# Layer 0 of a four-layer graph kernel sums x as two float32r halves, with POOL copying the adjacency

## The diff under test

Layer 0's x is kept as two float32r parts of 128 columns, with two columns of ones beside them, 258 columns in all. VectorE makes the upper part with two operations for each six blocks, POOL the lower part with a subtraction. The adjacency stays bf16 in its two buffers, from which it is stored as before; POOL copies it to float32r in five pieces of ten blocks (nine in the last) into three buffers, and the sums read those. The sums start five places later. One of two additions for each group's sum goes. In layer 2 the lower part is likewise made by POOL. The one-hot buffers and the tables have their own tensors now, some over a tile (oh) that POOL sets to zero again between layers 0 and 1, and layer 1's VectorE waits for that.

```diff
+    FIFTH = -(-NB // 5)
+    FIFTHS = [min(FIFTH, NB - FIFTH * k) for k in range(5)]
...
-            at1 = sb("at1", [P, NB * SL], BF, c=l2)
-            rests = sb("rests", [P, 2, CB * P], c=l2)
...
+            xhl = sb("xhl", [P, NB, 258], FR, c=halves0)
+            adj0 = sb("adj0", [P, 3, FIFTH * SL], FR, c=halves0)
+            atb = sb("atb", [P, 2, NB * SL], BF, c=halves0)
+            hotU = sb("hotU", [P, NU, P], BF, c=halves0)
+            hotV = sb("hotV", [P, NU, 352], BF, c=halves0)
+            over0 = sb("over0", [P, CB * P], c=halves0)
...
-            over = sb("over", [P, 2, CB * P], c=halves2)
+            over2 = sb("over2", [P, CB * P], c=halves2)
...
+            def split_hi(e, c, rows, hl, u, s_split):
+
                 b = slice(CB * c, min(CB * c + CB, NB))
-                return b, rests[:, c % 2, 0:(b.stop - b.start) * P].rearrange("p (b f) -> p b f", f=P)
-
-            def codes(e, d, s):
+                y, hi, u = rows[:, b, 0:128], hl[:, b, 0:128], u[:, 0:(b.stop - b.start) * P].rearrange(
+                    "p (b f) -> p b f", f=P)
+                if c:
+                    e.wait_ge(s_split, 2 * c)
+                e.scalar_tensor_tensor(out=u, in0=y, scalar=SPLIT, in1=y, op0=ALU.mult, op1=ALU.subtract).then_inc(s_split, 1)
+                e.wait_ge(s_split, 2 * c + 1)
+                e.scalar_tensor_tensor(out=hi, in0=y, scalar=SPLIT, in1=u, op0=ALU.mult, op1=ALU.subtract).then_inc(s_split, 1)
+
+            def split_lo(e, c, rows, hl, s_split, s_lo):
+                b = slice(CB * c, min(CB * c + CB, NB))
+                e.wait_ge(s_split, 2 * c + 2)
+                e.tensor_tensor(hl[:, b, 128:256], rows[:, b, 0:128], hl[:, b, 0:128].bitcast(F32), ALU.subtract).then_inc(
+                    s_lo, 1)
...
+            def buffer_free(e, s):
+
+                if s >= 2:
+                    e.wait_ge(s_full0, 5 * (s - 1))
+                    e.wait_ge(s_store0[s % 2], 16 * (s // 2))
...
+            LAG0 = 5
...
+                GT + LAG0, (8, 14, 20, 26, 32, 33, 34, 35, 36, 42, 48, 54, 60, 62), GT, 64)
...
+            def pool0(e):
+
+                e.wait_ge(s_x, 16)
+                for c in range(NCB):
+                    split_lo(e, c, xs, xhl, s_split0, s_lo0)
+                for u in range(5 * NS):
+                    s, k = u // 5, u % 5
+                    if k == 0:
+                        counted(e, s)
+                    if u >= 3:
+                        e.wait_ge(s_sum0, u - 2)
+                    n = FIFTHS[k] * SL
+                    e.tensor_copy(adj0[:, u % 3, 0:n], atb[:, s % 2, FIFTH * SL * k:FIFTH * SL * k + n]).then_inc(s_full0, 1)
+                e.wait_ge(s_ptab, 16 * NB)
+                for p in range(2):
+                    e.wait_ge(s_store0[p], 16 * len(range(p, NS, 2)))
+                e.memset(oh[:, :, :], 0.0).then_inc(s_clear0, 1)
+
             def sync0(e):
                 for s in range(NS):
-                    e.wait_ge(d0.count, END[s] + 1)
-                    if s == NS - 1 and END[s] - GT * s + 1 < GT:
-                        e.wait_ge(d0.blank, 1)
-                    e.dma_start(atab[s * P:(s + 1) * P, :], AT[s % 2].rearrange("p b c -> p (b c)")).then_inc(
-                        s_store0[s % 2], 16)
+                    counted(e, s)
+                    e.dma_start(atab[s * P:(s + 1) * P, :], atb[:, s % 2, :]).then_inc(s_store0[s % 2], 16)
 
             def vector0(e):
                 e.wait_ge(s_src, 16)
                 e.wait_ge(s_mid, 3)
                 e.wait_ge(s_prep_v, 30)
-                e.memset(ysp[:, :, 384:386], 1.0).then_inc(s_ones0, 1)
+                e.memset(xhl[:, :, 256:258].bitcast(F32), 1.0).then_inc(s_ones0, 1)
                 for q in range(N0):
-                    dense_hots(e, d0, q)
-                    dense_split_v(e, d0, q, x0)
-                    dense_blank(e, d0, q)
+                    source_hots(e, q)
+                    if q % 2 == 0 and q // 2 < NCB:
+                        if q == 0:
+                            e.wait_ge(s_x, 16)
+                        split_hi(e, q // 2, xs, xhl, over0, s_split0)
+                    if q == NT and END[NS - 1] - GT * (NS - 1) + 1 < GT:
+                        n = END[NS - 1] - GT * (NS - 1) + 1
+                        buffer_free(e, NS - 1)
+                        e.memset(AT[(NS - 1) % 2][:, :, S * n:SL], 0.0).then_inc(s_blank0, 1)
                     if q - 1 in KEEPS0:
-                        thirds_added(e, d0, KEEPS0[q - 1])
+                        s = KEEPS0[q - 1]
+                        h = held[0:SL, s % ND, 128:256]
+                        e.wait_ge(s_low0, s + 1)
+                        e.tensor_tensor(h, SUM[s % 2][0:SL, 0:128], h, ALU.add).then_inc(s_kept0, 1)
                     if q in NODES0:
-                        node_hots(e, NODES0[q], d0.node, d0.add, ND, B1[max(0, NODES0[q] - ND)] + 1)
+                        node_hots(e, NODES0[q], s_node0, s_add0, ND, B1[max(0, NODES0[q] - ND)] + 1)
                     for b, k in W0.get(q, []):
                         vector_post0(e, b, k)
 
             def scalar0(e):
-                e.wait_ge(s_x, 16)
                 for q in range(N0):
-                    dense_split_a(e, d0, q, x0)
-                    dense_counts(e, d0, q)
+                    counts(e, q)
                     if q in KEEPS0:
-                        thirds_kept(e, d0, KEEPS0[q], 385)
+                        s = KEEPS0[q]
+                        e.wait_ge(s_sum0, 5 * s + 5)
+                        if s >= ND:
+                            e.wait_ge(s_add0, B1[s - ND] + 1)
+                        e.activation(held[0:SL, s % ND, 128:258], SUM[s % 2][0:SL, 128:258], ACT.Copy).then_inc(s_low0, 1)
                     for b, k in W0.get(q, []):
                         scalar_post0(e, b, k)
 
             def tensor0(e):
                 e.wait_ge(s_ones0, 1)
                 for q in range(N0):
-                    dense_adjacency(e, d0, q)
-                    dense_sums(e, d0, q, 385)
+                    if q < NT:
+                        e.wait_ge(s_hot0, 2 * q + 2)
+                        if q >= 3:
+                            e.wait_ge(s_count0, q - 2)
+                        e.matmul(ADJ[q % 3][:, 0:S * NB], hotU[:, q % NU, :], hotV[:, q % NU, 0:S * NB], start=True,
+                                 stop=True).then_inc(s_adj0, 1)
+                    p = q - GT - LAG0
+                    g, i = p // GT, p % GT
+                    for h in range(NB * i // GT, NB * (i + 1) // GT) if 0 <= g < NS else ():
+                        u, c = 5 * g + h // FIFTH, h % FIFTH
+                        if c == 0:
+                            e.wait_ge(s_full0, u + 1)
+                        if h == 0 and g >= 2:
+                            e.wait_ge(s_kept0, g - 1)
+                        if g == 0 and h % CB == 0:
+                            e.wait_ge(s_lo0, h // CB + 1)
+                        m = e.matmul(SUM[g % 2][0:SL, 0:258], adj0[:, u % 3, c * SL:c * SL + SL], xhl[:, h, :],
+                                     start=h == 0, stop=h == NB - 1)
+                        if c == FIFTHS[u % 5] - 1:
+                            m.then_inc(s_sum0, 1)
                     for b in LASTS.get(ADDS0.get(q), []):
-                        add_nodes(e, b, 129, 128, d0.node, d0.kept, 2, s_mean0, 6, d0.add)
+                        add_nodes(e, b, 129, 128, s_node0, s_kept0, 1, s_mean0, 6, s_add0)
...
+                e.wait_ge(s_clear0, 1)
...
             def pool2(e):
 
+                for c in range(NCB):
+                    split_lo(e, c, hs, yhl, s_split2, s_lo2)
                 e.wait_ge(s_sum2, 3 * NS)
...
-                        split2(e, q)
+                        e.wait_ge(s_yout1, min(CB * q + CB, NB))
+                        split_hi(e, q, hs, yhl, over2, s_split2)
```

More of the change, by code:

```diff
@@ L1 @@
-from collections import namedtuple
 from contextlib import ExitStack
@@ L24 @@
 X2W = HROW + 5
-YW = 386
-Dense = namedtuple("Dense", "code hot adj count hi lo low blank sum kept node add")
 def plan(n_nodes, n_edges, n_rand):
@@ L409, in expected @@
             s_eat = [sem(f"s_eat{i}") for i in range(NEA)]
-            d0 = Dense(*(sem(f"s_{n}0") for n in Dense._fields))
+            s_code0, s_hot0, s_adj0, s_count0, s_split0, s_lo0, s_full0, s_blank0, s_sum0, s_low0, s_kept0, s_node0, s_add0, \
+                s_clear0 = (sem(f"s_{n}0") for n in ("code", "hot", "adj", "count", "split", "lo", "full", "blank", "sum",
+                                                     "low", "kept", "node", "add", "clear"))
             s_oh1, s_node1, s_sum1, s_kept1, s_add1, s_oh3, s_node3, s_sum3, s_kept3, s_add3 = (
@@ L419, in expected @@
             s_part2 = [sem(f"s_part2_{i}") for i in range(NAT)]
-            s_split2, s_full2v, s_full2a, s_sum2, s_low2, s_kept2, s_node2, s_add2, s_clear2 = (
```

(88 more changed lines are left out.)

## The computation

```python
def _layernorm(x):                      # over the last axis
    return (x - mean(x)) / sqrt(var(x) + eps)

# layer 0 (touched by the change)
agg = segment_sum(x[src], dst, 6250)
deg = maximum(segment_sum(ones, dst, 6250), 1.0)[:, None]
x = _layernorm(x + x @ w_self.T + b_self + (agg / deg) @ w_neigh.T + b_neigh)
# layer 1: an MLP of x[row] and edge_attr, mean over the edges of a node, a second MLP
# layer 2: neigh = segment_sum(x_comb[src], dst); relu((x_comb + neigh) @ W1 + b1) @ W2 + b2
# layer 3: graph attention with 4 heads, softmax over the edges of a node
```

## Where the time went without the edit

| what | before |
|---|---|
| median of 3 runs | 6173.1 us |
| the profiled execution, its own time | 6173.57 us |
| its span in the trace | 6168.3 us |
| busy over the span: TensorE, VectorE, ScalarE, POOL | 4919.9, 2737.6, 2123.9, 3118.1 us |
| TensorE, sum matmuls of layer 0 (4410) | 486.4 + 484.1 us |
| TensorE, count matmuls of layer 0 (1612) | 501.9 us |
| TensorE, sum matmuls of layer 2 (4410) | 566.7 us |
| VectorE, the two compares of a tile in layer 0 (1612 each) | 493.7 and 402.0 us |

### Its profile

One profiled execution on the slowest core, in us unless ns is written; L12 is line 12 of the kernel. 1 busy time (PEld: TensorE's weight loads), 2 busy tenths in 40 slices (PEclk: granted clock), 3 DMA queues, 4 the chain that ended last, 5 costly groups with the idle time before them and its releaser, 6 DMA issues.

```text
span 6168.3 us, 77062 instructions
## 1 busy us (share of the span) xinstructions
PE 4919.9 (80%) x25981; PEld 3855.0 (62%) x25981; DVE 2737.6 (44%) x10134; ACT 2123.9 (34%) x4022; POOL 3118.1 (51%) x3244
## 2 busy tenths in 40 slices
PE   5999999989999999999999999944454454454544
PEld 4777777756777777777777899943444443443443
DVE  7777777733333333333333444433343443443444
ACT  5777777722222222222222455511111111111112
POOL 0000000047777777777774000057777777777775
PEclk8999999999999999999999899966776776777777
DMA  3332323257777776777665677722222222222221
GB/s 136 128 124 122 127 122 127 120 183 209 208 207 207 207 207 203 204 204 204 204 201 151 202 233 235 235 67 54 55 55 55 54 55 54 55 55 54 54 54 43
DMA packets 479413, 844.34 MB, mean 137 GB/s; under 512 B 73764, under 2 KB 301652, under 8 KB 467508
## 3 DMA queue, kind: packets, MB, share of 16 engines
q1 hardware_dynamic: 335956, 509.23, 25.1%
q0 software_dynamic: 128960, 320.44, 20.0%
q10 hardware_dynamic: 14112, 9.74, 0.5%
HBM read 683.93 MB, written 155.18 MB: 136 GB/s over the span
## 4 chain that ended last, share of the span: by engine, by line
PE 64%; POOL 20%; issue 8%; DVE 4%; DMA 2%; ACT 2%; ACTq 0%; SPq 0%; POOLq 0%; DVEq 0%
POOL ring L494 20%; PE bank L979 16%; PE bank L966 11%; PE bank L671 10%; PE bank L1145 9%; PE bank L655 4%; PE bank L540 3%; DMA ring<-htab,src 2%; PE bank L1455 1%; PE bank L1419 1%; PE bank L1448 1%; PE bank L906 1%; PE bank L1426 1%; DVE ring L1350 1%; PE bank L903 1%
## 5 line engine op out<-in xcount | busy, mean ns | idle before, releaser
L494 POOL DMA_INDIRECT ring<-ptab,src x1612 | 1525.1, 946 | 1808.2 <-DMA ptab<-pO 1284.2
L494 POOL DMA_INDIRECT ring<-htab,src x1612 | 1584.3, 983 | 504.6 <-issue 473.3
L979 PE MATMUL bank<-ring,oh 128*126 128x384 f32 x3224 | 1219.3, 489 | 0.0
L935 DVE TENSOR_TENSOR ring<-bank,ring 128x512 f32<-128x512 f32 x806 | 552.4, 691 | 1396.9 <-PE bank L966 1120.4
L949 ACT ACTIVATE ring<-ring 128x1024 f32<-128x1024 f32 x403 | 425.5, 1056 | 1231.1 <-DVE ring L935 1231.1
L966 PE MATMUL bank<-w1e,ea 128*128 128x256 f32 x3224 | 832.5, 381 | 17.1 <-DVE ring L935 10.4
L966 PEld LDWEIGHTS bank<-w1e,ea 128*128 128x128 f32 x3224 | 614.6, 191 | 278.1 <-DVE ring L935 20.2
L1411 PE MATMUL bank<-ident,pk 128*72 128x128 f32 x90 | 38.5, 427 | 883.6 <-ACT pk L1373 883.6
L979 PEld LDWEIGHTS bank<-ring,oh 128*126 128x126 f32 x3224 | 591.6, 189 | 217.2 <-issue 0.3
L1455 PE MATMUL bank<-ring,oh 128*126 128x132 f32 x3224 | 580.0, 315 | 172.5 <-DVE ring L1350 169.1
L1455 PEld LDWEIGHTS bank<-ring,oh 128*126 128x126 f32 x3224 | 489.8, 215 | 254.0 <-DVE ring L1350 230.1
(11 more groups left out here) (258 smaller groups left out, 6001.4 us busy)
## 6 DMA issues: line engine op xcount, KB each, us to landing
ring<-ea_r SPq DMA_DIRECT2D x403, 256.0 KB, 4.1
ea<-ea_t SPq DMA_DIRECT2D x403, 256.0 KB, 3.2
adjb<-atab SPq DMA_DIRECT2D x180, 535.5 KB, 4.6
atab<-ring SPq DMA_DIRECT2D x45, 1543.5 KB, 5.2
atab<-at SPq DMA_DIRECT2D x45, 1543.5 KB, 5.2
adjb<-atab SPq DMA_DIRECT2D x90, 472.5 KB, 4.2
ring<-ptab,src POOLq DMA_INDIRECT x1612, 3.5
ring<-htab,src POOLq DMA_INDIRECT x1612, 2.6
```

Of the source, the lines that this page charges most:

```text
L494: return e.indirect_dma_start(o, None, table, bass.IndirectOffsetOnAxis(ap=src[:, t:t + 1], axis=0))
L935: e.tensor_tensor(group1(gi, m % 2), MLP[m % 3][:, :].rearrange("p (g f) -> p g f", g=2), group1(gi, m % 2), ALU.add).then_inc(s_edge, 1)
L979: e.matmul(SUM[s % 2][0:SL, 0:384], slots_of(s, i), rv1[:, t // G % NR1, t % G, :], start=i == 0, stop=t == END[s]).then_inc(s_sum1, 1)
```

## Timing with the edit

New time over old: 1.0141, so slower.

The changed kernel takes 6259.89 us (median of 6 runs, 6257.93 to 6260.73) against 6173.2 us (6 runs, 6169.29 to 6174.83): a ratio of 1.0141, with a 95% interval of 1.0128 to 1.0154. It is slower by 87 us.

The account below looks back on a forecast made before the run. The prediction took VectorE, held off by POOL's copies, to bound layer 0 at 14.4 us a group instead of TensorE; 6173 + 80 (copies) + 10 (lag and clearing) gave about 6270 us, range 5985 to 6390.

Parts of the forecast that it names:

- TensorE would gain about 180 us: Layer 0's 49 sum matmuls a group: 41 ns less each, 2.0 us a group, 180 us over 90 groups for TensorE alone.
- POOL keeps up: Layer 0's five POOL copies a group: 1.1 us a fifth, 5.3 us a group, which POOL can hold.
- A copy holds the compares off; 14.4 us a group, 80 us in all: Layer 0: each POOL copy stops VectorE's compares while it runs; 14.4 us a group, 0.9 more, 80 us over 90 groups.
- About 10 us for the lag and the clearing: Layer 0: five tiles more of lag (3.8 us) and POOL's 4.1 us clearing ahead of layer 1 add about 10 us.
- Layer 2's split would cost nothing much: Layer 2: the split moves one operation to POOL, for nothing much.
- The strongest way to the other side: Layer 0: copies leave VectorE alone, TensorE's 11.5 us a group stands, about 6000 us; chance of faster 0.42.

## Review

### Why the prediction came out right

The main cause of the 87 us is shown: while POOL converts a fifth of the adjacency, VectorE's compares stand still, so they average 384 and 407 ns instead of 249 and 306, and VectorE, busy 281 of 300 us, replaces TensorE as layer 0's limit. With the copies cut to 2 columns the kernel took 6004.5 us instead of 6259.9, and the compares 247 and 305 ns.

The forecast's terms add up to 6263 us, which it rounded to 6270; 6259.9 was measured. Its range, 5985 to 6390, also took in the opposite outcome of about 6000 us, so that the time lies in it says little. What speaks for it is the mechanism, and that is judged step by step.

**TensorE would gain about 180 us.** The size held, the reason given for it did not show. The forecast took the difference in length between a bf16 sum of 385 columns in layer 0 and a float32r one of 256 in layer 2, 41 ns, times 49, and TensorE's own pace as 11.5 us a group. In layer 0 the new sums last 326 ns where the old ones last 328: the length of one hardly moved. What moved is TensorE's busy time, from 13.1 us a group (290.5 of 300 us) to 10.9 (287.2 of 300 us with the copies cut to 2 columns). With these a group took 11.4 us, and the kernel 164 to 169 us less than before, the fixed costs included. That 41 ns gave nearly the right 2.2 us is luck.

**POOL keeps up.** This held, though its rate was mis-sized: forecast 1.1 us for 1260 columns from a memset, measured 1.30 us. POOL waited for others before its casts.

**A copy holds the compares off; 14.4 us a group, 80 us in all.** The mechanism held, and a group took 14.3 us. It was right partly by terms that cancel. The forecast had 9.8 us of VectorE's own work, 5.3 of copies, all of it lost, less 0.7. Measured are 9.2 us of own work (busy 242 of 300 us with the copies cut to 2 columns), 6.3 us of copies of which 4.2 are lost, and 0.9 us in which VectorE is idle. So a cast is longer than forecast, but less of it is lost: the compares grow by 0.85 us for a cast of 1.26 us, since some VectorE work runs inside it or is already under way when it starts. The idle time fits a cause that was not tried alone: three casts in a row delay the compares by more than the four tiles that they can run ahead, TensorE runs dry, and VectorE later waits for it. The forecast also called the compares four times as fast a column as POOL; its own figures, 0.27 and 0.85 ns, give three.

The Trainium skill (SBUF — State Buffer, section "Who interferes with whom", practical consequences) says that a GpSimd instruction and a VectorE one in a 2-port mode exclude each other for the whole instruction. By that rule the trace agrees: compares of 1.09, 1.32 and 1.22 us beside casts, 0.24 to 0.31 us otherwise, and an operation reading the accumulator bank unhindered at 0.35 us.

The forecast's 80 us can be checked more closely by the starts of the 343-column compares, one a tile. From the 21st tile (78.07 us before, 85.66 after) to the last (1253.2 and 1338.6 us) the changed kernel loses 77.8 us.

**About 10 us for the lag and the clearing.** Near the total of the rest, for another reason. Behind the last compare, where both lie, only 1.6 us more pass until the first gather of layer 1 (38.4 us against 36.8), though POOL's clearing alone is 4.1 us long. The 7.6 us still missing are lost by the 21st tile, while x is split, which the forecast left out: POOL's subtraction of two operands (768 columns, 1.67 us) also holds VectorE. Beside it seven compares last 1.67 to 1.79 us and a small cast of VectorE's 1.58, where 0.25 to 0.30 and 0.18 us are usual. How much of the 7.6 us that makes was not tried alone.

**Layer 2's split would cost nothing much.** It was mis-sized. POOL's subtraction holds the next piece's first VectorE operation, 2.60 us instead of 0.95, and the nine pieces take 30.1 us instead of 23.8; that is about what is lost (6.0 us) between the first gathers of layers 1 and 3. No run was made with this operation back on VectorE. Layer 3, whose operations the change leaves as they were, took 2105.7 us instead of 2112.3. In the kernel with the copies on VectorE it took 2112.5, so these 6.6 us are not shown to come from the change. In the total they cancel what layer 2 lost, and neither was forecast.

**The strongest way to the other side**, that the copies leave VectorE alone and the time is about 6000 us, has the right number for its condition: 6004.5 us was measured with the copies all but removed.

### What to carry to other kernels

Before giving work to an idle POOL, look at what VectorE does at that moment. If its operations are of a kind that stands still beside POOL, count most of POOL's time as VectorE's, and compare that with VectorE doing the work itself. Here 0.85 us of VectorE's time were lost for each copy on POOL, against 0.72 us for making it on VectorE, and with the copies on VectorE the kernel took 6150.8 us against 6259.9. When a limit is lifted from one engine, work out how much time the next one has free before counting the gain: copies of half the columns still fitted for the most part and cost 53 us, the other half cost 203.

### What the runs showed of the hardware

VectorE operations that stood still beside a POOL instruction: the bf16 compares of 128 and 343 columns (up to 1.28 and 1.39 us instead of 0.24 and 0.30), a float32 compare of 256 columns (five times 1.26 to 1.35 us instead of 0.34, the first at 782.64 us), a cast of 18 columns from int32 to float32 and the split's float32 operation of 768 columns, both beside POOL's two-operand subtraction (1.58 us instead of 0.18, 2.60 instead of 0.95). Operations that did not: the statistics of 128 float32 columns in the on-chip buffer (0.29 us), the scaling that reads an accumulator bank (0.35 us) and the reciprocal of one column (0.16 us). So neither bf16 nor the column rate alone tells which operation waits.

A POOL cast from bf16 to float32r of 1260 columns took 1.30 us, of 630 columns 0.78 us, of 2 columns 0.22 us. The same cast of 1260 columns on VectorE was 0.81 us long and let the next operation start after 0.72. A POOL subtraction with two operands took 1.67 us for 768 columns, 2.2 ns a column.

A compare whose source has every second element went from a median of 244 to 274 ns for 128 columns: 0.23 ns a column more. If the dense compare takes the 0.27 ns that the lengths of the two compares gave, that is an estimated 0.50 ns, about half the rate. At that rate it is still held by a POOL cast.
